# Quantised cross attention: odd units turned by DMA, even ones by TensorE four units behind the scores

**Profile.** One profiled execution on the slowest core, in us unless ns is written; L12 is line 12 of the kernel. 1 busy time (PEld: TensorE's weight loads), 2 busy tenths in 40 slices (PEclk: granted clock), 3 DMA queues, 4 the chain that ended last, 5 costly groups with the idle time before them and its releaser, 6 DMA issues. The chain is left out here.

```text
span 2234.4 us, 25766 instructions
## 1 busy us (share of the span) xinstructions
PE 1870.9 (84%) x8926; PEld 1088.3 (49%) x8926; DVE 1219.9 (55%) x2196; ACT 828.3 (37%) x1445; POOL 375.3 (17%) x384
## 2 busy tenths in 40 slices
PE   6899599853746776659999879999887999999998
PEld 4556246542312222535555543456555565555555
DVE  3457522466449998589999845435643222222223
ACT  2257211226246564258888621125421111111111
POOL 0100202010109996500000011120140000000000
PEclk9999699976878999855555589998997999999999
DMA  1100000110000000100000000000003223233220
GB/s 74 61 1 1 20 0 22 50 43 1 26 0 1 0 1 1 68 1 1 1 1 1 1 29 0 0 1 1 1 11 96 91 82 97 83 92 89 83 81 19
DMA packets 25005, 68.94 MB, mean 31 GB/s; under 512 B 3456, under 2 KB 10880, under 8 KB 23488
## 3 DMA queue, kind: packets, MB, share of 16 engines
q1 hardware_dynamic: 24896, 67.55, 9.6%
HBM read 66.23 MB, written 1.31 MB: 30 GB/s over the span
## 5 line engine op out<-in xcount | busy, mean ns | idle before, releaser
L2344 PE MATMUL psum<-XT,l3f_wgu 128*128 128x512 f32 x768 | 337.4, 592 | 0.0
L2386 DVE TENSOR_TENSOR l3f_h<-l3f_silu,psum 128x512 f32<-128x512 f32 x96 | 66.0, 688 | 363.4 <-ACT l3f_silu L2370 363.4
L2344 PEld LDWEIGHTS psum<-XT,l3f_wgu 128*128 128x128 f32 x768 | 145.9, 190 | 163.8 <-issue 161.4
L424 POOL TENSOR_TENSOR rstd<-var,minus_half 128x1 f32<-128x1 f32 x104 | 66.3, 637 | 910.7 <-DVE var L395 910.7
L2370 ACT ACTIVATE l3f_silu<-psum 128x512 f32<-128x512 f32 x96 | 57.3, 597 | 431.0 <-PE psum L2344 431.0
L2335 PE MATMUL psum<-l3f_wd,l3f_h 128*128 128x256 f32 x784 | 177.0, 379 | 0.0
L1627 POOL TENSOR_TENSOR l_drive<-l_area,l_xpad 128x512 f32<-128x512 f32 x128 | 158.4, 1270 | 90.7 <-ACT l_xpad L1645 90.7
L1930 ACT ACTIVATE l2x_rings<-psum,l2x_mx,l2x_q_s 128x1024 f32<-128x1024 f32 x128 | 154.2, 1205 | 47.5 <-DVE l2x_mx L1888 46.1
L2335 PEld LDWEIGHTS psum<-l3f_wd,l3f_h 128*128 128x128 f32 x784 | 149.0, 190 | 40.7 <-issue 23.0
L1601 PE MATMUL psum<-l_drive,consts 128*128 128x512 f32 x256 | 136.2, 635 | 37.7 <-DVE l_drive L1692 37.7
L1886 DVE TENSOR_REDUCE l2x_mx<-psum 128x1 f32<-128x1024 f32 x128 | 156.0, 1219 | 10.1 <-PE psum L1853 8.5
(11 more groups left out here) (440 smaller groups left out, 3064.8 us busy)
## 6 DMA issues: line engine op xcount, KB each, us to landing
l3f_wgu<-in_expert_gu SPq DMA_DIRECT2D x48, 256.0 KB, 2.6
l3f_c_all<-token_weights SPq DMA_DIRECT2D x32, 384.0 KB, 4.1
l3f_c_all<-token_weights SPq DMA_DIRECT2D x32, 256.0 KB, 4.2
l3f_wd<-in_expert_down SPq DMA_DIRECT2D x48, 128.0 KB, 2.4
l3f_c_all<-token_weights SPq DMA_DIRECT2D x32, 128.0 KB, 3.9
arena<-in_pack SPq DMA_DIRECT2D x1, 3660.0 KB, 12.5
arena<-in_pack SPq DMA_DIRECT2D x1, 3277.0 KB, 10.5
arena<-in_pack SPq DMA_DIRECT2D x1, 2688.0 KB, 10.2
```

The lines of the kernel that those rows point to most:

```text
L2344: last = nc.tensor.matmul(k.bank(2 * half + n), wgu[:, slot, c, n * P:(n + 1) * P], k.XT[:, c, half * HALF:(half + 1) * HALF], start=c == ...
```

**Old kernel.**

| what | value |
|---|---|
| time, median of 3 (lowest to highest) | 2234.82 us (2233.93 to 2235.67) |
| the profiled execution's own time | 2236.26 us |
| its span | 2234.4 us |
| mean granted TensorE clock over the span | 0.861 |
| the attention block, from the first maximum to the end | 978.5 to 1275.0 us |
| busy over the whole span: PE, DVE, ACT, POOL | 84%, 55%, 37%, 17% |

**Computes.**

```python
def _fq_unsigned(x, axis):
    s = jnp.max(x, axis=axis, keepdims=True) / 255.0
    s = jnp.maximum(s, 1e-08)
    q = jnp.clip(jnp.round(x / s), 0.0, 255.0) * s
    return x + jax.lax.stop_gradient(q - x)
...
q = (x @ Wq + bq).reshape(1, B * N, H, hd)
kv = (cond @ Wkv + bkv).reshape(1, -1, 2, H, hd)
k, v = (kv[:, :, 0], kv[:, :, 1])
scale = 1.0 / np.sqrt(hd).astype(np.float32)
q = jnp.transpose(q * scale, (0, 2, 1, 3))
k = jnp.transpose(k, (0, 2, 1, 3))
v = jnp.transpose(v, (0, 2, 1, 3))
q = _fq_sym(q, axis=-1)
k = _fq_sym(k, axis=-1)
v = _fq_sym(v, axis=2)
attn = jnp.einsum('bhqd,bhkd->bhqk', q, k)
attn = jax.nn.softmax(attn.astype(jnp.float32), axis=-1)
attn = _fq_unsigned(attn, axis=-1)
out = jnp.einsum('bhqk,bhkd->bhqd', attn, v)
out = jnp.transpose(out, (0, 2, 1, 3)).reshape(B, N, C)
return out @ Wp + bp
```

**Patch.** Units with an odd number are turned by a transposing DMA from SBUF to SBUF that SyncE issues; units with an even number are turned by TensorE four steps after their scores into one bank, and ScalarE copies them. Step i of TensorE multiplies unit i - 7. There are three pairs of score banks and not two, so the scores of unit i wait for the exponential of unit i - 3; the value products share one bank and not two. The factor 255 goes into the exponential's bias (its logarithm is added), and the unit is rounded by adding and subtracting 1.5 * 2^23, into bfloat16, in a ring of four. The turned units have a ring of six. The bias of the even units is computed by VectorE after its rounding, that of the odd ones by ScalarE. The end of a row of units on VectorE is in step u + 6 of the row's last unit u (u + 4 before), and its multiplication by 1/255 is gone. In the diff the removed lines of the attention block are cut; they stand in the kernel above.

```diff
@@ -28,6 +29,7 @@
 HALVES = T // HALF
 NEG_BIG = -1.0e30
 ROUND = 1.5 * 2.0 ** 23
+LOG_255 = math.log(255.0)
 
 STAGES = range(0, 12)
 
@@ -1741,7 +1743,6 @@
     groups = TILES * heads
     wq, wk, wv, wp = (w(n, DC) for n in ("wq", "wk", "wv", "wp"))
     bq, bk, bv, bp = (w(n) for n in ("bq", "bk", "bv", "bp"))
-    F16 = mybir.dt.float16
     with ExitStack() as ctx:
         q, kk = k.sb(ctx, "l2x_q", [P, TILES, D]), k.sb(ctx, "l2x_k", [P, TILES, D])
         vT = k.sb(ctx, "l2x_vT", [P, DC, T])
@@ -1752,12 +1753,13 @@
         vTi, v = k.sb(ctx, "l2x_vTi", [P, DC, T], BF16), k.sb(ctx, "l2x_v", [P, TILES, D], BF16)
         mx, sums = k.sb(ctx, "l2x_mx", [P, 4, 2]), k.sb(ctx, "l2x_sums", [P, 2, heads])
 
-        rings = k.sb(ctx, "l2x_rings", [P, 6 * T])
+        rings = k.sb(ctx, "l2x_rings", [P, 5 * T])
         e = rings[:, :3 * T].rearrange("p (n t) -> p n t", n=3)
-        e16 = rings[:, 3 * T:9 * T // 2].bitcast(F16).rearrange("p (n t) -> p n t", n=3)
-        pT = rings[:, 9 * T // 2:].bitcast(BF16).rearrange("p (n c t) -> p n c t", n=3, c=TILES)
+        whole = rings[:, 3 * T:5 * T].bitcast(BF16).rearrange("p (n t) -> p n t", n=4)
+        pT = q_stack[:, :, :, :].rearrange("p i h s -> p (i h s)")[:, :6 * T].rearrange("p (m n c t) -> p m n c t",
+                                                                                       m=2, n=3, c=TILES)
         k_stack = rings[:, :TILES * heads * slot // 2].bitcast(BF16).rearrange("p (i h s) -> p i h s", i=TILES, h=heads)
-        o, oT, f16_id = q, vT, k.sb(ctx, "l2x_id", [P, P], F16)
+        o, oT = q, vT
 
         def qkv(g, bank):
             if g < 16:
@@ -1788,7 +1790,6 @@
         with nc.Block("l2x_round_q") as block:
             @block.vector
             def _(dve):
-                nc.vector.tensor_copy(f16_id[:, :], k.identity[:, :])
                 k.link(dve, "dve_step", nc.vector.tensor_scalar(q[:, :, :], q[:, :, :], hd ** -0.5, None, ALU.mult))
                 fake_quantised(k, dve, by_group(q), groups, hd, q_s[:, :], inv[:, :], None)
                 nc.vector.engine_nop().then_inc(rounded_q, 1)
@@ -1835,110 +1836,123 @@
         project(k, "l2x_turn_kv", heads // 2 + 2, turn_kv, turn_kv_out)
 
 
...
+        units, lag = TILES * heads, 7
+        names = ("scores", "max_taken", "bias_by_dve", "bias_by_act", "exp", "rounded", "turned", "turned_copied", "added", "row")
+        scores, max_taken, bias_by_dve, bias_by_act, exp, rounded, turned_, turned_copied, added, row_done = (
+            k.sem("l2x_" + n) for n in names)
+        turned_into = [k.sem(f"l2x_turned_into{n}") for n in range(3)]
+        score_banks = lambda u: k.psum[:, 2 * (u % 3):2 * (u % 3) + 2, :]
+        by_dma = lambda u: u % 2 == 1
+        pT_of = lambda u: pT[:, u % 2, u // 2 % 3, :, :]
+
+        def wait_for_landed(eng, u):
+            eng.wait_ge(turned_into[u // 2 % 3], 16 * (u // 6 + 1))
+
         with nc.Block("l2x_attention") as block:
             @block.tensor
             def _(pe):
+                for i in range(units + lag):
+                    if i < units:
+                        tile, h = divmod(i, heads)
+                        rows = slice(h % 2 * slot, h % 2 * slot + 3 * hd)
+                        if i >= 3:
+                            pe.wait_ge(exp, i - 2)
+                        for half in range(HALVES):
+                            last = nc.tensor.matmul(score_banks(i)[:, half, :], qT[rows, h // 2, tile * P:(tile + 1) * P],
+                                                    kT[rows, h // 2, half * HALF:(half + 1) * HALF],
+                                                    start=True, stop=True)
+                        last.then_inc(scores, 1)
+                    if 4 <= i < units + 4 and not by_dma(i - 4):
+                        u = i - 4
+                        pe.wait_ge(rounded, u + 1)
+                        if u >= 2:
+                            pe.wait_ge(turned_copied, u // 2)
+                        for c in range(TILES):
+                            last = nc.tensor.transpose(k.bank(6).bitcast(BF16)[:, c * P:(c + 1) * P],
+                                                       whole[:, u % 4, c * P:(c + 1) * P], k.identity_bf[:, :])
+                        last.then_inc(turned_, 1)
+                    if i >= lag:
+                        u = i - lag
+                        tile, h = divmod(u, heads)
+                        if by_dma(u):
+                            wait_for_landed(pe, u)
+                        else:
+                            pe.wait_ge(turned_copied, u // 2 + 1)
+                        if h == 0 and tile:
+                            pe.wait_ge(row_done, tile)
+                        for c in range(TILES):
+                            last = nc.tensor.matmul(k.bank(7)[:, h * hd:(h + 1) * hd], pT_of(u)[:, c, :],
+                                                    v[:, c, h * hd:(h + 1) * hd], start=c == 0, stop=c == TILES - 1)
+                        last.then_inc(added, 1)
+
+            @block.vector
+            def _(dve):
+                for i in range(units + lag - 1):
+                    if i < units:
+                        dve.wait_ge(scores, i + 1)
+                        if i >= 4:
+                            dve.wait_ge(exp, i - 3)
+                        nc.vector.tensor_reduce(mx[:, i % 4, 0:1], score_banks(i), AX.XY, ALU.max,
+                                                negate=True).then_inc(max_taken, 1)
+                    if 2 <= i < units + 2:
+                        u = i - 2
+                        dve.wait_ge(exp, u + 1)
+                        if u >= 4:
+                            if by_dma(u):
+                                wait_for_landed(dve, u - 4)
+                            else:
+                                dve.wait_ge(turned_, u // 2 - 1)
+                        nc.vector.tensor_scalar(whole[:, u % 4, :], e[:, u % 3, :], ROUND, -ROUND,
+                                                ALU.add, ALU.add).then_inc(rounded, 1)
+                    if i < units and not by_dma(i):
+                        dve.wait_ge(max_taken, i + 1)
+                        nc.vector.tensor_scalar(mx[:, i % 4, 1:2], mx[:, i % 4, 0:1], q_s[:, i:i + 1], LOG_255,
+                                                ALU.mult, ALU.add).then_inc(bias_by_dve, 1)
+                    if i >= lag and (i - lag + 2) % heads == 0:
+                        tile = (i - lag + 2) // heads - 1
+                        dve.wait_ge(added, heads * (tile + 1))
+                        if tile:
+                            dve.wait_ge(row_done, tile)
+                        k.link(dve, "dve_step", nc.vector.reciprocal(k.recip[:, :], sums[:, tile % 2, :]))
+                        nc.vector.tensor_tensor(
+                            o[:, tile, :].rearrange("p (h d) -> p h d", h=heads),
+                            k.bank(7)[:, :D].rearrange("p (h d) -> p h d", h=heads),
+                            k.recip[:, :].unsqueeze(2).broadcast_to([P, heads, hd]), ALU.mult).then_inc(row_done, 1)
+
+            @block.scalar
+            def _(act):
                 for i in range(units + 4):
                     if i < units:
                         tile, h = divmod(i, heads)
...
+                        if by_dma(i):
+                            act.wait_ge(max_taken, i + 1)
+                            nc.scalar.activation(mx[:, i % 4, 1:2], mx[:, i % 4, 0:1], ACT.Copy, bias=LOG_255,
+                                                 scale=q_s[:, i:i + 1]).then_inc(bias_by_act, 1)
+                            act.wait_ge(bias_by_act, i // 2 + 1)
+                        else:
+                            act.wait_ge(bias_by_dve, i // 2 + 1)
                         if i >= 3:
                             act.wait_ge(rounded, i - 2)
                         if h == 0 and tile >= 2:
                             act.wait_ge(row_done, tile - 1)
...
+                        nc.scalar.activation(e[:, i % 3, :], score_banks(i).rearrange("p b t -> p (b t)"),
                                              ACT.Exp, bias=mx[:, i % 4, 1:2], scale=q_s[:, i:i + 1],
                                              accum_out=sums[:, tile % 2, h:h + 1]).then_inc(exp, 1)
...
+                    if i >= 3 and i - 3 < units and not by_dma(i - 3):
+                        u = i - 3
+                        act.wait_ge(turned_, u // 2 + 1)
+                        if u >= 6:
+                            act.wait_ge(added, u - 5)
+                        nc.scalar.activation(pT_of(u), k.bank(6).bitcast(BF16)
+                                             .rearrange("p (c t) -> p c t", c=TILES), ACT.Copy).then_inc(turned_copied, 1)
+
+            @block.sync
+            def _(sp):
+                for u in range(1, units, 2):
+                    sp.wait_ge(rounded, u + 1)
+                    if u >= 6:
+                        sp.wait_ge(added, u - 5)
```

(58 more changed lines are left out.)

**Predicted.** The prediction took VectorE to bound the attention block: 279.2 us less 37.0 is 242, and filling, draining, last transfer and row ends make it about 259, 37 less than 296.5. So 2197 us, range 2172 to 2268.

**Outcome.** Change in run time: -2.6%.

| | before | after |
|---|---|---|
| time, median (lowest to highest), us | 2235.41 (2233.68 to 2271.03) | 2180.43 (2178.99 to 2213.9) |
| ratio with its 95% interval | | 0.9743 (0.971 to 0.9776) |
| profiled execution, its span, us | 2236.26, 2234.4 | 2180.94, 2179.1 |
| attention block, first maximum to last division, us | 978.5 to 1274.8: 296.3 | 977.9 to 1217.4: 239.5 |
| first to last maximum, us; a unit (by 127) | 289.2; 2.277 | 231.6; 1.823 |

Some executions of either kernel took about 30 us more at a lower granted clock (the highest values above); the ratios leave them out, the medians and extremes do not. The kernel is 55.0 us faster, and the attention block is 56.8 us shorter; the rest of the program takes 1939.6 us of the span and not 1938.1.

The account below looks back on a forecast made before the run.

Parts of the forecast that it names:

- VectorE stays the bound: Attention block: VectorE, busy 279.2 of 296.5 us, would still set the pace after the change, at 242 us.
- 242 us of work: VectorE's busy time in the attention block after the change: 279.2 less 37.0 us taken off it.
- 17 us of waits: Attention block, added to VectorE's work: filling and draining 6 us, last transfer a few, eight row ends some 1.3 each.
- copies (21.9 in the prediction): VectorE in the attention block: its copies of turned units go away, 21.9 us less.
- biases (13.7): VectorE in the attention block: half of its small multiplications go away, 13.7 of 27.4 us.
- row ends (1.4): VectorE in the attention block: one small operation per row of units goes away, 1.4 us less.
- The row ends and the tail: Attention block: VectorE waits some 1.3 us for value products at each of 8 row ends; filling and draining add 6 us.
- A transfer up to 3.9 us each costs nothing: Transposing transfers on the idle DMA queues: one per two units, so up to 3.9 us each is free.
- The bias on ScalarE: ScalarE in the attention block makes 64 small biases, at perhaps 0.2 us each.
- 228 forecast: ScalarE's time in the attention block: 32.5 us less copying but 64 biases more, about 228 us.
- 215 forecast: TensorE's time in the attention block: without 512 of 1024 turning products, about 215 us even at half clock.

**Why the prediction was right, and for which reason it was not.**

The prediction was 2197 us, in 2172 to 2268, faster; the chip gave 2180.4 us (2235.4 before). Direction and range held, but the gain was forecast at 37 us and is 55, and the reason was only half the right one.

**The main cause.** The block went from 2.277 to 1.823 us a unit because half of the turning went to DMA, which takes it off TensorE and off PSUM, and because the scores got a third pair of PSUM banks, which that made affordable. Neither does it alone. With two pairs, and all else of the change in place, the kernel took 2237.6 us, or 2231.3 us with VectorE's biases directly behind their maxima. With three pairs and no transfers, which leaves one bank for turned units, it took 2248.5 us; with neither, and VectorE's biases directly behind their maxima, 2236.5 us. Only both together reach 2180.4 us.

**What the third pair does.** It cuts a loop between engines: exponential, scores into the pair that it frees, and then either maximum, rounding and bias, or turning and copy, and the exponential two units later. With two pairs these loops measured 4.40 and 4.30 us for two units, while no engine was busy over 90% of the time (with the 4.30 us loop VectorE 251.1 of 291.6 us, TensorE 222). Besides, the division of a row on VectorE then waits for TensorE at each of the eight row ends, 14 to 15 us in all. With three pairs, and half of the turning off TensorE, the scores are ready ahead of time, each engine runs at its own stream, and of the waits at the row ends 3.5 us are left.

**What the transfers do.** The kernel has eight PSUM banks. Three pairs of scores and one bank of value products leave one for turned units, and turning every unit through one bank puts its copy into a loop: 2.36 us a unit. The transfers go from SBUF to SBUF, so that bank serves only every second unit. They also take 0.43 us a unit off TensorE, which had no room (the granted clock was 0.50): with TensorE given this turning back as dead work the kernel took 2215.7 us, 35 more, at 39.7 busy us of 40. How much the longer lag and the shared bank of value products did was not tried; both stood in every run, and so did the division of a row one step ahead of its last value products, to which the waits at the row ends belong.

**"VectorE stays the bound", by its sum of busy times: half right.** It is the bound after, together with ScalarE. But taking work off it was not enough: with two pairs of score banks, VectorE's biases directly behind their maxima and the transfers, VectorE was busy 251.1 us in the block, 28 less than before, and the kernel took 2231.3 us, a gain of 4. The loops over two pairs and the row ends then held nearly the pace of before. In the kernel before it was not the banks: its scores waited for an exponential to free them just once, 2.9 us, against 65 us in all in the run with two pairs. VectorE was not alone there either. Its stream, below, is 2.13 us a unit without the row ends, and TensorE's, where it waited for nothing, is the same:

```profile
1099.97 1.03 PE L1853 MATMUL psum<-l2x_kT,l2x_qT 48*128 48x512 bf16 x2
...
1100.93 1.04 PE L1863 MATMUL psum<-l2x_id,l2x_rings 128*128 128x128 f16 x8
...
1101.76 0.41 PE L1874 MATMUL psum<-l2x_v,l2x_rings 128*128 128x16 bf16 x8
...
1102.10 1.03 PE L1853 MATMUL psum<-l2x_kT,l2x_qT 48*128 48x512 bf16 x2
```

Scores, turning and value products: 1099.97 to 1102.10, 2.13 us. Two equal streams handed units to each other, and waits in turn (15.1 us of TensorE's turning for a rounding, 8.5 us of the maximum for scores) make up most of the rest to 2.277. The prediction read 279 busy of 296.5 us as one bound with the others close behind; it didn't ask what would hold the pace once VectorE and TensorE were both relieved, and the third pair, without which nearly nothing is gained, is not in its sum. In that its nearness is luck: the same sum would have given 2197 us for the kernel with two pairs, which took 2231 to 2238.

**The sum: 242 us of work and 17 us of waits; measured 235 and 4.5.** Both terms were mis-sized. VectorE's work fell by 44.1 us (279.19 to 235.05), not 37.0, because the prediction priced instructions by their length and not from start to start. Here is VectorE before, one unit with a copy:

```profile
1100.04 0.68 DVE L1896 TENSOR_SCALAR l2x_rings<-l2x_rings 128x1024 f16<-128x1024 f32 x1
...
1100.64 0.68 DVE L1903 TENSOR_SCALAR l2x_rings<-psum 128x1024 bf16<-128x1024 f16 x1
...
1101.24 1.21 DVE L1886 TENSOR_REDUCE l2x_mx<-psum 128x1 f32<-128x1024 f32 x1
...
1102.49 0.21 DVE L1888 TENSOR_SCALAR l2x_mx<-l2x_mx,l2x_q_s 128x1 f32<-128x1 f32 x1
1102.62 0.68 DVE L1896 TENSOR_SCALAR l2x_rings<-l2x_rings 128x1024 f16<-128x1024 f32 x1
...
1103.22 1.21 DVE L1886 TENSOR_REDUCE l2x_mx<-psum 128x1 f32<-128x1024 f32 x1
```

Maximum to bias 1.25, bias to rounding 0.13, rounding to the next 0.60: 1.98 us a unit, and 0.60 for each fourth copy, 2.13 with it, 2.18 with the row ends. And after:

```profile
1099.13 1.21 DVE L1895 TENSOR_REDUCE l2x_mx<-psum 128x1 f32<-128x1024 f32 x1
...
1100.26 0.68 DVE L1905 TENSOR_SCALAR l2x_rings<-l2x_rings 128x1024 bf16<-128x1024 f32 x1
...
1100.86 1.21 DVE L1895 TENSOR_REDUCE l2x_mx<-psum 128x1 f32<-128x1024 f32 x1
...
1101.99 0.68 DVE L1905 TENSOR_SCALAR l2x_rings<-l2x_rings 128x1024 bf16<-128x1024 f32 x1
...
1102.59 0.20 DVE L1909 TENSOR_SCALAR l2x_mx<-l2x_mx,l2x_q_s 128x1 f32<-128x1 f32 x1
1102.72 1.21 DVE L1895 TENSOR_REDUCE l2x_mx<-psum 128x1 f32<-128x1024 f32 x1
```

Maximum to rounding is 1.13 us, since nothing here waits for the maximum, then 0.60, and 0.13 for a bias in every second unit: 3.59 us for two units, 1.80 a unit, 1.83 with the row ends' 0.62 us in 16 units, which is what the block shows (1.823). The wait behind the maximum, 0.12 us for each of 128 units or 15.4 us, was in no term of the prediction. From start to start the change took off 19.2 us of copies (21.9 in the prediction), 8.3 of biases (13.7), 15.4 of waits (none) and 1.8 at row ends (1.4): 44.7 us, near the 44.1 measured. With all biases put back behind their maxima the kernel took 2202.7 us, 22 more. The Trainium skill, page "VectorE: DVE Perf Modes", section "The DRAIN you can't avoid", says of eight chained copies that a semaphore after each costs nothing extra. No run here repeats that case; where a small instruction waits for what a reduction has just written, this trace shows these 0.12 us more than where the next instruction has nothing to wait for.

**The row ends and the tail: 17 us of waits, measured 4.5.** The prediction let VectorE wait 1.3 us at each of eight row ends, and added 6 us for filling and draining. It waited at one, the last, 3.5 us for the value products (the row of L1916 below); at the others the products were there in time. That hangs on TensorE being ahead: VectorE waited 14 to 15 us there with two pairs, and 14.3 with three pairs and all of the turning on TensorE.

```profile
L1916 DVE RECIPROCAL recip<-l2x_sums 128x16 f32<-128x16 f32 x8 | 2.0, 253 | 3.5 <-PE psum L1884 3.5
```

**"A transfer up to 3.9 us each costs nothing": right as far as it was tried.** One lands in 3.0 us, and TensorE waited for one just once, 0.3 us; a time near 3.9 us was not tried. A plain load of the same 256 KB lands in 2.6 us. SyncE's queue is held 1.23 us by each, of 3.6 us between two. The Trainium skill, page "Advanced Engine Details and Errata", section "X-Bar Transpose (TRN2)", says that transposing transfers are as fast as regular ones; this trace is near that, with 3.0 us here and 2.6 us for the plain one, which comes from HBM.

**The bias on ScalarE: 0.2 us forecast, 0.29 measured**, 18.8 us in all, and with it ScalarE's stream is 3.61 us for two units (VectorE's 3.59), so the two are equally full. In the block ScalarE was busy 230 us (228 forecast) and TensorE 223 (215 forecast).

**What to carry to other kernels.**

Before summing what a change takes off the busiest engine, look whether another engine's stream is as long, and follow the loop through each double-buffered bank: producer, consumer, what stands between them in each engine's queue, divided by the number of buffers. Where that pace is as slow as the busiest engine's, relief of the engine gives nothing until the ring is deepened, and a DMA that does an engine's work may be worth about as much for the buffer that it frees as for the time (33 and 35 us here, the first by subtraction). Price an engine's stream from start to start, and put an instruction between a small result and its reader on the same engine.

**What the runs showed of the hardware that was not expected.**

A transposing DMA of 128x1024 bfloat16 values from SBUF to SBUF, 256 KB, lands in 3.0 us (3.0 to 3.7), 64 of 64. The issue, and the packets of the stretch from 970 to 1240 us:

```profile
L1955 SPq DMA_TRANSPOSE l2x_q_stack<-l2x_rings x64: 1231/1232/1631, 984.1 to 1213.2; - x64
```

```profile
DMA packets 67611, 17.14 MB, mean 63 GB/s; under 512 B 67584, under 2 KB 67584, under 8 KB 67584
```

Each issue holds SyncE's queue 1.23 us, and the data goes in 67584 small packets, 1056 for each of 64 transfers, some 250 bytes each. The 16 DMA engines were busy 38% of the block at 71 GB/s; by that share alone, doubled to 76%, a transfer for every unit would fit, an estimate that was not tried. VectorE's wait for its own reduction costs 0.12 us (1.25 us from start to start with it, 1.13 without). TensorE was granted half clock (0.50, 1.2 GHz) through the block in every run, whether it was busy 30 of 40 us or 39.7.
